# Counts by target tile, and a last pass of static sums that loads and adds its outcome inside itself

**Profile.** How to read it: one execution, slowest core, us unless ns; L and a number is a source line. 1 busy time by engine, 2 the same in 40 slices (tenths; PEclk the granted TensorE clock), 3 DMA queues, 4 the chain that set the end, 5 groups by cost and what they waited for, 6 DMA issues and landing times. The chain is left out here.

```text
span 2110.9 us, 31267 instructions
## 1 busy us (share of the span) xinstructions
PE 1723.6 (82%) x10491; PEld 1224.4 (58%) x10491; DVE 949.7 (45%) x2140; ACT 506.1 (24%) x1181; POOL 358.3 (17%) x444
## 2 busy tenths in 40 slices
PE   3779999949889366999849999999999615799990
PEld 2668999948879263666524445555444315466660
DVE  8888999966664453445550001110100455233334
ACT  3437888851110011221120000000000101222220
POOL 0103333311000003332100000000000000455550
PEclk7999999979999657999969999999999855999995
DMA  4023444430001541333096534445655070122226
GB/s 80 25 67 117 136 139 139 137 110 2 2 2 62 125 161 50 112 97 100 10 225 162 152 102 108 112 112 139 174 149 152 0 220 25 45 57 58 59 50 183
DMA packets 117678, 208.83 MB, mean 99 GB/s; under 512 B 31659, under 2 KB 93534, under 8 KB 117063
## 3 DMA queue, kind: packets, MB, share of 16 engines
q1 hardware_dynamic: 83860, 174.59, 29.9%
q0 software_dynamic: 25056, 23.92, 4.3%
q10 hardware_dynamic: 8650, 8.87, 1.7%
HBM read 141.46 MB, written 68.19 MB: 99 GB/s over the span
## 5 line engine op out<-in xcount | busy, mean ns | idle before, releaser
L2040 PE MATMUL bank_w<-strips_w,room_w 125*128 125x500 f32 (+1 forms) x700 | 268.9, 546 | 19.2 <-POOL strips_w L1925 17.2
L2040 PE MATMUL bank_w<-strips_w,later_w 125*128 125x500 f32 (+1 forms) x700 | 264.1, 539 | 3.2 <-DVE aggT_w L2103 1.6
L2040 PEld LDWEIGHTS bank_w<-strips_w,room_w 125*128 125x128 f32 x700 | 128.4, 193 | 161.9 <-issue 161.5
L2040 PEld LDWEIGHTS bank_w<-strips_w,later_w 125*128 125x128 f32 x700 | 126.3, 191 | 141.4 <-issue 139.5
L815 DVE TENSOR_TENSOR hot_b<-hot_b,marks 125x1512 bf16<-125x1512 bf16 (+1 forms) x175 | 151.0, 863 | 23.1 <-DVE hot_b L808 0.8
L908 PE MATMUL p_cw<-hot_b 125*125 125x252 bf16 x625 | 152.0, 279 | 6.0 <-ACT counts L859 1.9
L911 PE MATMUL p_cw<-hot_b 125*125 125x126 bf16 x1250 | 151.0, 221 | 0.0
L911 PEld LDWEIGHTS p_cw<-hot_b 125*125 125x125 bf16 x1250 | 145.6, 139 | 0.0
L1098 PE MATMUL p_agg<-xparts,counts 125*125 125x192 bf16 x1250 | 111.0, 251 | 35.3 <-PEq L63 35.3
L844 POOL COPY degs_now<-marks 125x16 bf16 (+3 forms) x175 | 90.0, 515 | 275.2 <-PE p_cw L911 192.8
L1098 PEld LDWEIGHTS p_agg<-xparts,counts 125*125 125x125 bf16 x1250 | 109.3, 141 | 35.6 <-issue 35.6
(11 more groups left out here) (416 smaller groups left out, 2679.0 us busy)
## 6 DMA issues: line engine op xcount, KB each, us to landing
strips_w<-weights_dram SPq DMA_DIRECT2D x50, 875.0 KB
strips_w<-weights_dram SPq DMA_DIRECT2D x50, 492.2 KB
weights_dram<-h SPq DMA_DIRECT2D x100, 218.8 KB
w_first<-in_L_ffn_w_dram SPq DMA_DIRECT2D x16, 1024.0 KB
weights_dram<-h SPq DMA_DIRECT2D x75, 164.1 KB
w_all<-in_L_ffn_W_dram SPq DMA_DIRECT2D x16, 512.0 KB
y_u<-results_dram SPq DMA_DIRECT2D x10, 560.0 KB
strips_w<-weights_dram SPq DMA_DIRECT2D x50, 101.6 KB
```

The lines of the kernel that those rows point to most:

```text
L2040: mm = nc.tensor.matmul(bank[2 * c + f][:, 0:k * P], rows[:, s, f * 128:(f + 1) * 128], strips[:, n % RING, lo:lo + k * P], start=(s == 0) ...
```

**Old kernel.**

| | before |
|---|---|
| median of 3 runs | 2112.64 us (2106.35 to 2116.4) |
| the profiled execution's own time | 2112.6 us |
| its span in the trace | 2110.9 us |
| mean granted TensorE clock | 0.898 of full speed |
| TensorE matmuls (PE) | 82% of the span busy |
| TensorE weight loads (PEld) | 58% |
| VectorE (DVE) | 45% |
| ScalarE (ACT) | 24% |
| GpSimd (POOL) | 17% |
| DMA | 208.83 MB, mean 99 GB/s |

**Task.**

```python
def _L0_gnn_ref(x, W_static, b_static, W1, b1, W2, b2, W_aggr, b_aggr, edge_index):
    src, dst = (edge_index[0], edge_index[1])
    x_conv = x[:, :P]          # P is 64 here
    x_skip = x[:, P:]
    x_static = x_conv
    for i in range(K):         # K is 3
        x_static = jax.nn.relu(_gcn_conv(x_static, src, dst, W_static[i], b_static[i]))
    ew = jax.nn.gelu(x @ W1 + b1, approximate=False) @ W2 + b2
    x_dyn = x_conv[dst] * ew[src]
    x_dyn_agg = jax.ops.segment_sum(x_dyn, src, num_segments=x.shape[0])
    x_out = x_static + x_dyn_agg
    x_full = jnp.concatenate([x_out, x_skip], axis=-1)
    return x_full @ W_aggr + b_aggr
...
x = x + _L0_gnn_ref(_layernorm(x, axis=-1), ..., edge_index)
x = x + _L0_ffn_ref(_layernorm(x, axis=-1)[None], ...)[0]
x = x + _L1_gnn_ref(...)
x = x + _L1_ffn_ref(...)
```

**Modification.** Counts are stored as `[target tile, source tile, 125]`. The first 4 target tiles lie in the memory of `g.xr`, the other 21 in `g.room`. A new function `last_sums` takes the place of the third `static_sums` and of `first_gnn_out`: when the first 4 target tiles have been used, SyncE loads `x` over them; after 9, it loads the skip product over the front of `g.room`; GpSimd adds the bias to it. From target tile 16 on, TensorE turns and multiplies up to three finished tiles behind each target tile, VectorE adds the products to `g.xr`, and what is left follows at the end. The clearing of `g.results` moves to the second pass. Addresses in functions that this input does not run are adapted (cut here).

```diff
 FIRST = GROUPS[0]      # new; 4
@@ build_blocks, ScalarE
-                    nc.scalar.copy(g.counts[:, bass.ds(s, 1), lo:lo + k * P].rearrange("p a (u e) -> p (a u) e", e=P),
+                    counts, at = (g.counts, BASES[j] - FIRST) if j else (g.first_counts, 0)
+                    nc.scalar.copy(counts[:, at:at + k, bass.ds(s, 1), :].rearrange("p u a e -> p u (a e)"),
                                    p_cw[r][:, 0:k, 0:P]).then_inc(ev_c, 1)
@@
+def counts_of(g, d):
+    return g.first_counts[:, d] if d < FIRST else g.counts[:, d - FIRST]
@@ static_sums (now for i = 0 and 1 alone; go_on is gone)
-                if i == 2:
+                if i == 1:
                     clear_rows(nc, pool, zero, g.results.rearrange("n d -> (n d)"), cleared, clear_out)
...
-                        mm = nc.tensor.matmul(p_agg[b][0:P, 0:3 * C0], g.counts[:, s, d * P:(d + 1) * P],
+                        mm = nc.tensor.matmul(p_agg[b][0:P, 0:3 * C0], counts_of(g, d)[:, s, :],
@@
-def first_gnn_out(nc, g):
+def last_sums(nc, g):
+    RING, FROM = 4, 16
+    now = g.parts[0]
+    xr, skip = g.xr, g.room[:, 0:2 * T * D].bitcast(F32).rearrange("p (t c) -> p t c", t=T)
...
+        FEW = 5
+        part = lambda c: slice(FEW * c, FEW * (c + 1))
+        begun = lambda k: 0 if k < FROM else min(3 * (k - FROM + 1), k - 1)
+        tiles = lambda k: range(begun(k - 1), begun(k))
+            def _(sp):
+                sp.dma_start(wa[:], g.L0_gnn_W_aggr[0:C0, :]).then_inc(wa_in, 16)
+                sp.dma_start(ba[:], g.L0_gnn_b_aggr[None, :].to_broadcast([P, D])).then_inc(ba_in, 16)
+                sp.wait_ge(aggregated, FIRST)
+                for c in range(NM):
+                    move(sp, xr[:, part(c), :], g.x.rearrange("(t p) d -> p t d", p=P)[:, part(c), :], x_in[c])
+                sp.wait_ge(aggregated, FIRST + 5)
+                for c in range(NM):
+                    move(sp, skip[:, part(c), :], g.skip[:, part(c), :], skip_in[c])
+            def _(pool):
+                pool.wait_ge(ba_in, 16)
+                for c in range(NM):
+                    pool.wait_ge(skip_in[c], 32)
+                    nc.gpsimd.tensor_tensor(skip[:, part(c), :], skip[:, part(c), :],
+                                            ba[:, None, :].to_broadcast([P, FEW, D]), ALU.add).then_inc(skipped, 1)
+            def _(pe):
+                def turn(q):
+                    pe.wait_ge(h_ready, q + 1)
+                    if q >= 2:
+                        pe.wait_ge(turn_read, q - 1)
+                    nc.tensor.transpose(p_turn[q % 2][0:C0, 0:P], row(g.h, q), g.ident[0:P, 0:P]).then_inc(turned, 1)
+                def multiply(q):
+                    pe.wait_ge(turn_read, q + 1)
+                    if q >= RING:
+                        pe.wait_ge(out_read, q - RING + 1)
+                    nc.tensor.matmul(p_out[q % RING][0:P, 0:D], hT[:, q % 2, :], wa[:], start=True,
+                                     stop=True).then_inc(out_done, 1)
+                def turn_and_multiply(first, last):
+                    for q in range(first, last):
+                        turn(q)
+                        if q > first:
+                            multiply(q - 1)
+                    multiply(last - 1)
+                for k in range(T):
+                    if k >= 2:
+                        pe.wait_ge(agg_read, k - 1)
+                    for s in range(T):
+                        mm = nc.tensor.matmul(p_agg[k % 2][0:P, 0:3 * C0], counts_of(g, k)[:, s, :],
+                                              now[:, s, :, :].rearrange("p k c -> p (k c)"),
+                                              start=(s == 0), stop=(s == T - 1))
+                    mm.then_inc(aggregated, 1)
+                    if k == 0:
+                        pe.wait_ge(wa_in, 16)
+                    if begun(k) > begun(k - 1):
+                        turn_and_multiply(begun(k - 1), begun(k))
+                turn_and_multiply(begun(T - 1), T)
+            def _(act):
+                for q in range(T):
                     act.wait_ge(turned, q + 1)
+                    if q >= 2:
+                        act.wait_ge(out_done, q - 1)
+                    nc.scalar.copy(hT[:, q % 2, :], p_turn[q % 2][0:C0, 0:P]).then_inc(turn_read, 1)
+            def _(dve):
+                def update(k, b):
...
+                def base(c):
+                    dve.wait_ge(x_in[c], 32)
+                    dve.wait_ge(skipped, c + 1)
+                    V.tensor_tensor(xr[:, part(c), :], xr[:, part(c), :], skip[:, part(c), :], ALU.add).then_inc(based, 1)
+                def add(q):
+                    dve.wait_ge(based, q // FEW + 1)
+                    dve.wait_ge(out_done, q + 1)
+                    V.tensor_tensor(xr[:, q, :], xr[:, q, :], p_out[q % RING][0:P, 0:D],
+                                    ALU.add).then_inc(out_read, 1)
+                bases = 0
+                for k in range(T):
+                    update(k, k % 2)
+                    for q in tiles(k):
+                        while bases * FEW <= q:
+                            base(bases)
+                            bases += 1
+                        add(q)
...
+                for q in range(begun(T - 1), T):
+                    add(q)
@@ program
-                g.room = graph.enter_context(nc.sbuf_tensor(unique("counts"), [P, T * N + 3], BF16, side="right"))
-                g.counts = g.room[:, 0:T * N].rearrange("p (t n) -> p t n", n=N)
+                g.xr = whole.enter_context(nc.sbuf_tensor(unique("xr"), [P, T, D], F32, side="right"))
+                g.room = graph.enter_context(nc.sbuf_tensor(unique("counts"), [P, (T - FIRST) * N + 3], BF16, side="right"))
+                g.first_counts = g.xr[:].rearrange("p t c -> p (t c)").bitcast(BF16)[:, 0:FIRST * N].rearrange(
+                    "p (d s e) -> p d s e", d=FIRST, s=T)
+                g.counts = g.room[:, 0:(T - FIRST) * N].rearrange("p (d s e) -> p d s e", d=T - FIRST, s=T)
...
-            for i in range(3):
+            for i in range(2):
                 add_high_counts(nc, g, i)
                 static_sums(nc, g, i)
-        g.xr = keep(whole, "xr", [P, T, D], F32)
-        first_gnn_out(nc, g)
+            add_high_counts(nc, g, 2)
+            last_sums(nc, g)
```

More of the change, by code:

```diff
@@ L632, in _ @@
                 nc.vector.memset(g.room[:], 0.0)
+                nc.vector.memset(g.xr[:], 0.0)
                 nc.vector.memset(g.deg[:], 0.0)
@@ L649 @@
 NG = len(GROUPS)
+FIRST = GROUPS[0]
 EPS = 1e-5
@@ L851, in evacuate @@
                 def evacuate(s, v, i, j, fresh):
-                    n, r, k, lo = s * NG + j, (v * NG + j) % R, GROUPS[j], BASES[j] * P
+                    n, r, k = s * NG + j, (v * NG + j) % R, GROUPS[j]
                     act.wait_ge(counted, n + 1)
@@ L1049, in clear_rows @@
     pool.wait_ge(done, -(-n // 10) * 16)
+def counts_of(g, d):
+    return g.first_counts[:, d] if d < FIRST else g.counts[:, d - FIRST]
 def static_sums(nc, g, i):
-    go_on = i < 2
     now, after = g.parts[i % 2], g.parts[(i + 1) % 2]
@@ L1065, in static_sums @@
         scaled_ready, split_step = sem("scaled_ready"), sem("split_step")
-        zero = sb("zero_s", [P, 5 * D], F32) if i == 2 else None
+        zero = sb("zero_s", [P, 5 * D], F32) if i == 1 else None
         cleared, clear_out = sem("cleared_s"), sem("clear_out_s")
@@ L1071, in over_tiles @@
         def over_tiles(body):
-            for d in range(T + 3 if go_on else T):
+            for d in range(T + 3):
                 body(d, d % 2)
@@ L1118, in body @@
                         aggregate(d, b)
-                    if go_on and within(d - 2):
+                    if within(d - 2):
                         multiply(d - 2, b)
-                    if go_on and within(d - 1):
+                    if within(d - 1):
                         turn(d - 1, 1 - b)
@@ L1145, in body @@
                         take_turned(d - 1, 1 - b)
-                if go_on:
-                    over_tiles(body)
+                over_tiles(body)
             @block.vector
@@ L1162, in update @@
                     dve.wait_ge(before_relu, d + 1)
-                    if go_on and again(d):
+                    if again(d):
                         dve.wait_ge(h_turned, d - 1)
[L1165 to L1169, removed]
+                    V.tensor_scalar_max(h_now[:, b, :], summed[:, b, 1, :], 0.0).then_inc(h_ready, 1)
                 def split(n, b):
@@ L1187, in body @@
                         update(d, b)
-                    if go_on and within(d - 3):
+                    if within(d - 3):
                         split(d - 3, 1 - b)
@@ L1192, in _ @@
                 dve.wait_ge(h_ready, T)
-def first_gnn_out(nc, g):
+def last_sums(nc, g):
+    RING, FROM = 4, 16
+    now = g.parts[0]
+    xr, skip = g.xr, g.room[:, 0:2 * T * D].bitcast(F32).rearrange("p (t c) -> p t c", t=T)
     with stage(nc) as (ctx, sem):
```

(60 more changed lines are left out.)

**After the run.** Change in run time: -1.1%.

The changed kernel takes 2087.48 us (median of 4 runs, 2086.42 to 2088.31) against 2111.19 us before in the same comparison: a ratio of 0.9887, with a 95% interval of 0.9864 to 0.991, or 23.7 us less. The profiled execution took 2086.4 us, with a span of 2084.6 us and a mean granted clock of 0.904. The gain is clear of noise and small: about 1%.

The account below looks back on a forecast made before the run. TensorE was taken to set the third pass's pace, with an output stage of 52 us behind it. Removing that stage and adding some 25 us of work gains 27 us, giving 2086 us, range 2074 to 2098 us.

Parts of the forecast that it names:

- an output stage of 52 us goes: After the third pass, from 684 to 736 us: the change takes this 52 us off the path as a stage.
- some 25 us of work come into the third pass: Third pass: TensorE's turning and multiplying, 16 us, waits for ScalarE's copies, 5.5 us, and the last tile's chain, 3 us.
- 30 us of the stage go to loading: Output stage after the third pass: 30 of its 52 us go to loading x and the skip product, 6.5 MB.
- GpSimd and VectorE work beside TensorE: Third pass: the work brought in on GpSimd and VectorE runs alongside TensorE, adding nothing to the path.
- Turning and multiplying inside the pass: Third pass, TensorE: 0.65 us a tile, 16 us for 25 tiles; seven groups of three wait about 0.8 us each.
- 3 us for the last tile: End of the third pass: the last tile's chain of sum, turn, copy, product and add adds 3 us.
- The rival: ScalarE's 175 copies of counts, 0.9 instead of 0.537 us: about 40 us onto the path, 2126 us; slower by over 0.5%: 0.04.
- Clearing a DRAM tensor in the second pass: Second pass: the clearing moved there is hidden, with no time added to the path.

**Why the prediction was right, and where its reasons were not.**

**The time.** I forecast 2086 us: an output stage of 52 us goes, some 25 us of work come into the third pass for it, a gain of 27 us. The change took the kernel from 2111.19 to 2087.48 us, 23.7 us less. The main cause is that ScalarE no longer holds up the output work with loads that it issues itself: the kernel before, with only those loads issued by SyncE instead, chunk by chunk beside the others, took 2090.84 us, 18.6 us less.

By the traces the sum held but for one term. I count from the third pass's first product to the first record in which the next stage reads the result, and call this the stretch: it went from 107.95 to 86.76 us, a gain of 21.2 us where I had 27. From the pass's last product, at 682.65 us, to that record, at 737.24 us, the old stage took 54.6 us. About 33 us came in for it: 25 us of turning, multiplying and waits, as forecast, and 8.5 us of a stall that I had put at nothing. The remaining 2.5 us of the gain lie outside the stretch, in stages that the change hardly touches; that they brought the time nearer to the forecast is luck.

**The step "30 us of the stage go to loading" was half of the story.** In that stage ScalarE issued the ten loads of `x` itself and was held for 24.2 us, from 685.5 to 709.7 us, before it copied the first turned tile; TensorE's products and VectorE's adds came after that. I read the 30 us off a view that shows a busy DMA and an idle TensorE, and did not ask what TensorE waited for. Moving the issue of these loads to SyncE took 17.9 us off the stretch with no overlap at all; it also makes the chunks land in turn, and the two effects were not taken apart. The changed kernel with its loads and adding held back until after the pass took 2091.51 us. So most of the measured gain can be had from the order of work within the old stage. Putting the loads inside the pass brought 3 to 4 us more by the times, where the intervals overlap, and 3.3 or 9.4 us by the stretch, against the one kernel or the other. This wrong reading did not enter the sum, since the whole stage was taken away whatever had made it long.

**The step "GpSimd and VectorE work beside TensorE" failed.** GpSimd's five additions of the bias, 2.88 us each, stretched five of VectorE's operations from 0.22 to 0.28 us to between 2.5 and 2.8 us; TensorE waited, its granted clock stood at 0.50 from 681 to 685 us, and the pass was 8.5 us late by its end. With the bias moved into the product as a 65th row, and no addition on GpSimd, the kernel took 2071.65 us, 15.8 us less than the changed kernel, of which 10.9 us lie in the stretch. In that form the overlap is worth more: with loads and adding after the pass the same kernel took 2090.2 us, 18.6 us more, of which 12.4 us lie in the stretch.

**Turning and multiplying inside the pass: right in size, worth nothing in place.** I had 21.5 us for 25 tiles with their waits, and 3 us for the last tile. A group of three tiles added 2.58 us to a target tile (4.64 against 2.06 us; I had read a target tile as 2.15), 18 us for seven groups; four tiles and the barrier made some 7 us more. But the placing tile by tile gains nothing by itself: with the bias in the product it took 2071.65 us, and with all turning, multiplying and adding after the pass 2071.45 us. The work has much the same length in either place: inside the pass TensorE sets its pace, and after it TensorE and VectorE are both nearly full, busy for 10.39 and 10.86 of 11 us. With GpSimd's additions left in, adding after the pass took 2097.62 us, 10 us more than the changed kernel, since TensorE's tail ran at a granted clock of 0.50. The clock had been back at 1.00 for 14.4 us before it fell there, so it was not simply left over from the stall; why it fell was not settled.

**The rival.** I named a slower copy of counts on ScalarE, because its runs now lie apart, as the strongest way to a slower kernel. It did not come about: copies of 125 by 500 went from a mean of 579 to 583 ns, those of 125 by 375 from 481 to 483 ns. Clearing a DRAM tensor in the second pass instead of the third was hidden but for 0.8 us: that pass with its start and end took 75.3 us after and 74.5 us before.

So the time was forecast by a sum whose main terms held, the stage that goes and TensorE's work that comes. The engines brought into the pass did not run beside each other, which cost 8.5 us; 2.6 us more of old stage than I had counted, and 2.5 us outside the stretch, made up for part of that.

**What to carry to other kernels.**

Before a stage is hidden behind another, ask what its engines wait for: an engine that issues large loads itself can be held by them, here for 24.2 us, and moving the issue to SyncE, one line moved, took 18.6 us off the kernel, where the whole change took 23.7. Work moved onto GpSimd is not free for VectorE: look for VectorE's operations with both operands in SBUF in the same stretch, or fold the addition into a product that runs anyway. And moving TensorE's own work into a stage that TensorE already paces gained nothing here (2071.65 against 2071.45 us); moving loads there did (2090.2 to 2071.45 us).

**What the runs showed of the hardware that was not expected.**

- ScalarE spent 24.2 us on issuing ten loads of 3.2 MB in all, with other loads of 3.3 MB under way; single issues took from 0.39 to 9.99 us.
- A VectorE operation of 0.28 us took up to 2.71 us under a GpSimd addition of 2.88 us, ending less than 0.1 us after it. One of 1.49 us, with both operands in SBUF as well, took 3.38 us and ended 1.36 us after the addition. A reduction out of PSUM (0.34 us) and an add with one operand in PSUM (0.42 us) did not change.
- A turn and a product of 64 rows by 256 columns followed each other 0.85 us apart per tile at full clock, and the pair with a 65th row about 0.6 us: from a turn's start to its neighbour product's start 0.23 against 0.11 us. The Trainium skill, "TensorEngine Tiling (Array Packing)", section "Key Properties", says that changing the tiling mode drains TensorE. No run here shows whether 64 rows count as such a mode.
- With the loads held back, TensorE stood idle from 688 to 693 us and the granted clock stood at 0.50 for the rest of the stage, though TensorE was busy for 21.0 of 21.0 us from 697 to 718 us. With the loads inside the pass and the adding after it, the clock went from 1.00 to 0.50 in a tail in which TensorE was busy for 30.97 of 32 us.
